# An attention and FP4 FFN layer on one core: last FFN pair tile by tile, reach check behind it, all step orders rewritten

### What is the reference?

```python
q, k, v = heads(Wq), heads(Wk), heads(Wv); k = k / max(norm(k), 1e-12)
rho = (1 - sigmoid(Wl * k + bl)) * sigmoid(Wg * k + bg)
S = rho * S + (1 - rho) * outer(v, k);  y = q @ S          # a scan over the tokens
x = layernorm(x + y @ Wo.T)
def quant(x):                                              # blocks of 16
    scale = max(max(abs(xb)) / 6, 1e-12)
    return GRID[searchsorted(MID, abs(xb / scale))] * sign(xb) * scale
h = silu(quant(x) @ quant(w_gate).T) * (quant(x) @ quant(w_up).T)
x = layernorm(x + quant(h) @ quant(w_down).T)
```

### What was edited?

The last FFN pair (15) is split into its two tiles in every step from silu times up to the store, each with its own PSUM region for maxima and for the down product. judge_reach goes behind the last quantise on VectorE, and count_far behind the last down product into another PSUM region. For pair 14 round_h and quantise_h move from GpSimd to VectorE. The step functions of the attention and the hardware loops of the FFN's first pass are gone: all steps are written out, in new orders on TensorE, ScalarE, VectorE and GpSimd, with a few more waits where the order no longer implies them (norm_k, centre, max_x, pad, max_h). v is still copied from PSUM by VectorE. No other operation is added or dropped. The core of the diff:

```diff
+        ps_last = [ps[:, t, 0:P + 2] for t in range(PT)]
+        last_max = [ps[:, 6 + t, FF:FF + HB // 2] for t in range(PT)]
+        last_inv = [ps[:, 6 + t, FF + NB:FF + NB + HB // 2] for t in range(PT)]
...
-            return isinstance(g, int) and PAIRS - 1 <= g < PAIRS
+            return isinstance(g, int) and PAIRS <= g < PAIRS
+
+        def last_pair(g):
+
+            return isinstance(g, int) and g == PAIRS - 1 and not first_run
...
+                if last_pair(g):
+                    for t in range(PT):
+                        sp.wait_ge(S["normed2"], PAIRS + t)
+                        sp.dma_start(out_d[(PT * g + t) * P:(PT * g + t + 1) * P, :],
+                                     y_out[:, 1, t, :]).then_inc(S["stored_b"], 16)
+                    return
...
-                after(pe, "h_quantised", g + 1)
+                after(pe, "h_quantised", g + 2 if last_pair(g) else g + 1)
...
-                pe.wait_ge(S["siluted"], PAIRS)
-                pe.matmul(ps_g[0:1, 0, 0:1], far[:, :], ones[:, 0:1], start=True, stop=True).then_inc(S["counted"], 1)
-
-            def step(j, p):
...
+            def down_last(t):
+                after(pe, "siluted", PAIRS)
+                after(pe, ("h_copied0", "h_copied1")[t], PAIRS)
+                for c, (at, rows) in enumerate(CH):
+                    pe.matmul(ps_last[t], hqT[0:rows, 1, t, c, :], wdT[0:rows, c, :],
+                              start=(c == 0), stop=False, skip_group_check=True)
+                pe.matmul(ps_last[t][:, 0:P], ident, x1[:, PT * (PAIRS - 1) + t, :], start=False, stop=True,
+                          skip_group_check=True).then_inc(S["down"], 1)
 
...
-            scores(1, 1, 0)
+            q_proj(3, 1)
+            scores(2, 0, 1)
+            k_proj(4, 0)
             o_proj(0, 0)
-            sum_squares(3, 1)
+            sum_squares(4, 0)
+            v_proj(3, 1)
             turn_u(1, 1)
-            v_proj(2, 0)
-            q_proj(3, 1)
-            for j in range(4, GROUPS):
-                step(j, j % 2)
...
             down(13, 1)
+            turn_h0(14, 0)
             turn_h1(14, 0)
-            turn_h0(14, 0)
             down(14, 0)
             turn_h0(15, 1)
             turn_h1(15, 1)
-            down(15, 1)
+            down_last(0)
+            down_last(1)
...
+            def square_last(t):
+                act.wait_ge(S["h_normed"], PAIRS + t)
+                after(act, "h_based", PAIRS - 1)
+                nc.scalar.activation(h_step[:, t], ps_up[1][:, t], ACT.Square, scale=STEP_GAIN).then_inc(S["h_stepped"], 1)
+
+            def base_last(t):
+                after(act, "h_rounded", PAIRS - 1)
+                act.wait_ge(S["h_stepped"], PAIRS + t)
+                nc.scalar.activation(h_magic[:, t], h_step[:, t], ACT.Identity, bias=step_base[:, 0:1]).then_inc(S["h_based"], 1)
+
+            def copy_res_last(t):
+                after(act, "normed2", PAIRS - 2)
+                act.wait_ge(S["down"], PAIRS + t)
+                nc.scalar.copy(res2[:, 1, t], ps_last[t]).then_inc(S["res2_done"], 1)
+
+            def square_res_last(t):
+                act.wait_ge(S["res2_done"], PAIRS + t)
+                nc.scalar.activation(squares[:, t, :], res2[:, 1, t, 0:P], ACT.Square, scale=ROOT_P,
+                                     bias=res2[:, 1, t, P + 1:P + 2],
+                                     accum_out=sum_sq[:, 1, t:t + 1]).then_inc(S["squared2"], 1)
+
+            def norm_out_last(t):
+                after(act, "stored_b", 8 * PAIRS - 16)
+                act.wait_ge(S["shift2_done"], PAIRS + t)
+                nc.scalar.activation(y_out[:, 1, t, :], res2[:, 1, t, 0:P], ACT.Identity, scale=rstd2[:, 1, t:t + 1],
+                                     bias=shift2[:, 1, t:t + 1]).then_inc(S["normed2"], 1)
 
...
+            exp_gam(0, 0)
             exp_lam(0, 0)
-            exp_gam(0, 0)
             copy_q(0, 0)
+            square_k(1, 1)
             log_decay(0, 0)
-            square_k(1, 1)
-            square_w()
             log_ss(1, 1)
             root_k(1, 1)
+            exp_lam(1, 1)
...
+            square_last(0)
             copy_h1(13, 1)
+            norm_out(11, 1, 5)
+            base_last(0)
             square_res(12, 0)
-            norm_out(11, 1, 5)
-            square_h(15, 1)
             copy_res(13, 1)
-            base_h(15, 1)
...
+            copy_res_last(0)
+            square_res_last(0)
+            copy_res_last(1)
+            square_res_last(1)
             norm_out(14, 0, 7)
-            norm_out(15, 1, 7)
+            norm_out_last(0)
+            norm_out_last(1)
...
+            def product_last(t):
+                after(dve, "siluted", PAIRS)
+                after(dve, "upped", PAIRS)
+                v.tensor_tensor(ps_up[1][:, t], silu[:, 1, t], ps_up[1][:, t], ALU.mult).then_inc(S["hidden"], 1)
+
+            def max_last(t):
+                after(dve, "scaled", PAIRS)
+                dve.wait_ge(S["hidden"], PAIRS + t)
+                v.tensor_reduce(last_max[t], blocks(ps_up[1][:, t]), AX.X, ALU.max,
+                                apply_absolute_value=True).then_inc(S["h_amaxed"], 1)
+
+            def pad_last(t):
+                after(dve, "x_normed", PAIRS)
+                after(dve, "h_inverted", PAIRS - 2)
+                dve.wait_ge(S["h_amaxed"], PAIRS + t)
+                v.tensor_scalar(last_inv[t], last_max[t], SIXTH, SCALE_MIN,
+                                ALU.mult, ALU.max).then_inc(S["padded"], 1)
+
+            def scale_last(t):
+                after(dve, "h_quantised", PAIRS - 2)
+                dve.wait_ge(S["h_amaxed"], PAIRS + t)
+                v.tensor_scalar(block_scale[:, 1, half_blocks(t)], last_max[t], -1.0 / 6.0, -SCALE_MIN,
+                                ALU.mult, ALU.min).then_inc(S["scaled"], 1)
+
+            def invert_last(t):
+                after(dve, "h_normed", PAIRS - 1)
+                dve.wait_ge(S["padded"], PAIRS + 2 + t)
+                v.reciprocal(block_inv[:, half_blocks(t)], last_inv[t]).then_inc(S["h_inverted"], 1)
+
+            def norm_last(t):
+                dve.wait_ge(S["scaled"], PAIRS + 2 + t)
+                dve.wait_ge(S["h_inverted"], PAIRS + t)
+                v.tensor_tensor(blocks(ps_up[1][:, t]), blocks(ps_up[1][:, t]), over_blocks(block_inv[:, half_blocks(t)]),
+                                ALU.mult).then_inc(S["h_normed"], 1)
+
+            def sum_last(t):
+                after(dve, "h_rounded", PAIRS - 1)
+                dve.wait_ge(S["h_based"], PAIRS + t)
+                v.tensor_tensor(h_sum[:, t], h_magic[:, t], ps_up[1][:, t], ALU.add).then_inc(S["h_summed"], 1)
+
+            def round_last(t):
+                after(dve, "h_quantised", PAIRS - 1)
+                dve.wait_ge(S["h_summed"], PAIRS + t)
+                v.tensor_tensor(h_round[:, t * FF:(t + 1) * FF], h_magic[:, t], h_sum[:, t],
+                                ALU.subtract).then_inc(S["h_rounded"], 1)
+
+            def quantise_last(t):
+                after(dve, "h_turned1", PAIRS - 2)
+                after(dve, "h_turned0", PAIRS - 2)
+                dve.wait_ge(S["scaled"], PAIRS + 2 + t)
+                dve.wait_ge(S["h_rounded"], PAIRS + t)
+                v.tensor_tensor(blocks(b_q[:, 1, t * FF:(t + 1) * FF]), blocks(h_round[:, t * FF:(t + 1) * FF]),
+                                over_blocks(block_scale[:, 1, half_blocks(t)]), ALU.mult).then_inc(S["h_quantised"], 1)
 
             def step2(j, p, i):
                 o = p ^ 1
...
+            norm_k(0, 0)
             max_w()
-            norm_k(0, 0)
             pad_w()
+            invert_w()
             copy_v(0, 0)
-            invert_w()
-            norm_w()
             scan(0, 0)
             tail(0, 0)
+            norm_k(1, 1)
+            mark(0, 0)
+            middle(0, 0)
             mask(0, 0, 1)
-            middle(0, 0)
...
-            product(15, 1)
-            max_h(15, 1)
+            product_last(0)
+            max_last(0)
+            product_last(1)
+            pad_last(0)
+            max_last(1)
+            scale_last(0)
+            invert_last(0)
+            pad_last(1)
+            norm_last(0)
             sum_h(14, 0)
-            pad(17, 1)
-            scale(17, 1)
-            invert_h(15, 1)
-            norm_h(15, 1)
+            round_h(14, 0)
+            invert_last(1)
+            scale_last(1)
+            quantise_h(14, 0)
+            norm_last(1)
+            sum_last(0)
+            round_last(0)
+            mark(7, 1)
+            quantise_last(0)
+            sum_last(1)
+            round_last(1)
+            quantise_last(1)
             judge_reach()
-            sum_h(15, 1)
-            round_h(15, 1)
-            quantise_h(15, 1)
             tell_far()
...
+            def root_out_last(t):
+                after(pool, "normed2", PAIRS - 2)
+                after(pool, "rstd2_done", PAIRS - 1)
```

(384 more changed lines are left out.)

478 lines of the change are left out of this document (274 added, 204 removed).

### What did one profiled run look like?

The page is one execution under the profiler, slowest core; times in us unless marked ns, Lnnn a source line. Parts: engine busy times, 40 slices in busy tenths (PEclk is TensorE's granted clock), DMA queues, the critical chain, the costliest instruction groups (busy, mean ns, idle before and its releaser), DMA issues.

```text
span 205.5 us, 3869 instructions
## 1 busy us (share of the span) xinstructions
PE 168.9 (82%) x1027; PEld 117.0 (57%) x1027; DVE 175.0 (85%) x464; ACT 161.2 (78%) x351; POOL 116.4 (57%) x147
## 2 busy tenths in 40 slices
PE   7768697999999978497596989998889899898650
PEld 2123364766567657265344666866667677667540
DVE  1399498799999999999949999999999999979800
ACT  2389779989999983943553879999999999989882
POOL 0005826736556472440466758778877787798731
PEclk9999999999999999979759999999999999999997
DMA  6995000000000000000000000000000000000112
GB/s 180 373 298 161 0 3 3 0 0 3 0 2 3 0 3 3 2 0 0 0 0 0 3 0 27 16 11 29 26 26 26 26 26 10 15 29 29 42 36 65
DMA packets 7337, 7.57 MB, mean 37 GB/s; under 512 B 592, under 2 KB 5904, under 8 KB 7184
## 3 DMA queue, kind: packets, MB, share of 16 engines
q1 hardware_dynamic: 6608, 6.46, 10.1%
q10 hardware_dynamic: 704, 0.84, 1.4%
HBM read 5.20 MB, written 2.10 MB: 35 GB/s over the span
## 4 chain that ended last, share of the span: by engine, by line
DVE 33%; PE 32%; issue 18%; ACT 5%; POOL 4%; DMA 3%; SPq 1%; DVEq 1%; ACTq 0%; POOLq 0%
DVE ps L1259 5%; PE ps L453 4%; PE ps L465 3%; PE ps L405 3%; DMA w_raw<-w_up 3%; DVE x_sum L1247 2%; PE ps L367 2%; DVE ps L1263 2%; DVE ps L1212 2%; PE ps L348 2%; DVE ps L1276 2%; PE ps L358 2%; PE ps L353 2%; PE ps L341 2%; DVE cum L1127 2%
## 5 line engine op out<-in xcount | busy, mean ns | idle before, releaser
L496 PE MATMUL ps<-wdT,hqT 128*128 128x130 f32 (+1 forms) x192 | 27.4, 278 | 4.1 <-ACT hqT L791 2.8
L496 PEld LDWEIGHTS ps<-wdT,hqT 128*128 128x128 f32 (+1 forms) x192 | 24.7, 190 | 8.1 <-ACT hqT L786 3.4
L1617 POOL TENSOR_TENSOR h_round<-h_magic,h_sum 128x704 f32<-128x704 f32 x15 | 25.3, 1688 | 5.5 <-DVE h_sum L1282 5.1
L1581 POOL TENSOR_TENSOR log_inv<-log_gates 128x512 f32<-128x512 f32 x8 | 10.2, 1273 | 29.3 <-DVE cum L1127 29.3
L1611 POOL TENSOR_TENSOR b_q<-x_round,block_scale 128x256 f32<-128x256 f32 x16 | 10.1, 631 | 27.2 <-DVE x_round L1253 27.2
L453 PE MATMUL ps<-wgT,xqT 128*128 128x352 f32 x64 | 24.0, 500 | 1.5 <-ACT xqT L765 1.5
L465 PE MATMUL ps<-wuT,xqT 128*128 128x352 f32 x64 | 23.9, 500 | 0.5 <-DVE h_sum L1282 0.5
L1624 POOL TENSOR_TENSOR b_q<-h_round,block_scale 128x704 f32<-128x704 f32 x15 | 20.8, 1386 | 0.2
L465 PEld LDWEIGHTS ps<-wuT,xqT 128*128 128x128 f32 x64 | 13.2, 208 | 8.6 <-issue 3.1
L770 ACT ACTIVATE silu<-ps 128x704 f32<-128x704 f32 x16 | 12.1, 754 | 7.2 <-PE ps L453 6.8
L1259 DVE TENSOR_TENSOR ps<-silu,ps 128x704 f32<-128x704 f32 x16 | 14.2, 890 | 3.8 <-PE ps L465 3.7
(11 more groups left out here) (143 smaller groups left out, 501.7 us busy)
## 6 DMA issues: line engine op xcount, KB each, us to landing
out<-y_out SPq DMA_DIRECT2D x16, 128.0 KB, 1.8
xT<-x_by_feature SPq DMA_DIRECT2D x1, 1536.0 KB, 8.6
xT<-x_by_feature ACTq DMA_DIRECT2D x2, 256.0 KB, 4.8
wqkv<-w_qkv SPq DMA_DIRECT2D x1, 192.0 KB, 3.7
consts<-const SPq DMA_DIRECT2D x1, 192.0 KB, 4.0
w_raw<-w_down ACTq DMA_DIRECT2D x1, 176.0 KB, 4.4
w_raw<-w_up ACTq DMA_DIRECT2D x1, 128.0 KB, 4.2
w_raw<-w_gate SPq DMA_DIRECT2D x1, 128.0 KB, 5.1
```

The source lines that it names most:

```text
L496: pe.matmul(ps_dn[:, t, :], hqT[0:rows, p, t, c, :], wdT[0:rows, c, :], start=(c == 0), stop=False, skip_group_check=True)
L1617: gp.tensor_tensor(h_round[:, :], h_magic[:, :, :].rearrange("p t f -> p (t f)"), h_sum[:, :, :].rearrange("p t f -> p (t f)"), ALU.subtra ...
```

### How fast was the old version?

| what | value |
|---|---|
| time, median of 3 runs | 208.23 us (205.10 to 208.26) |
| the profiled execution's own time | 207.3 us |
| its span | 205.5 us |
| VectorE busy | 175.0 us (85%), 464 instructions |
| TensorE matmul busy | 168.9 us (82%) |
| ScalarE busy | 161.2 us (78%) |
| GpSimd busy | 116.4 us (57%) |
| mean granted TensorE clock | 0.969 |

### Faster or slower?

Slower: a run takes 3.0% more time than it did.

The changed kernel takes 211.85 us (median of 4 runs, 211.16 to 213.11), the kernel before 207.14 us beside it; the ratio is 1.030 with a 95% interval of 1.024 to 1.036. It is slower by 3%, where 203.2 us were predicted.

The account below looks back on a forecast made before the run. The prediction took TensorE and VectorE to bound the kernel, with gains only in the gaps between stages (2 us) and the tail (3 us): 208.2 - 5 = 203.2 us, range 199.5 to 207.0 us.

Parts of the forecast that it names:

- Inside these stretches: Attention (TensorE 15.00, VectorE 14.30 of 15.00 us busy) and FFN (VectorE 19.34 of 20.00): reordering wins almost nothing.
- Fill of the pipeline and hand-over from attention to FFN: Gaps between stages: key projections and norms sent ahead, hand-over rearranged, to win an estimated 2 of 5.3 us of VectorE waits.
- the 2.6 us wait for the key norm: VectorE's one wait for the key norm of an early group, part of the 5.3 us of gaps.
- the hand-over's 2.7 us wait: VectorE's one wait for the matmuls of up before the FFN, part of the 5.3 us of gaps.
- Tail: Kernel's end: last quantise about 0.7 us earlier, one tile instead of two behind it saving some 2.3 us; together 3 us.
- Writing the loop out: Claimed not to shorten the full attention and FFN stretches; no cost was set for it.
- The strongest way to the other side: New orders put a wait of some 0.9 us into each of 8 attention groups, costing 7 us: about 210 us.
- the 8% for slower: Whole kernel: chance 0.08 of slower by over 2%, against 0.52 for faster and 0.40 for within 2%.

### Why was the prediction wrong?

The main cause of the measured outcome (211.85 against 207.14 us) is collisions between VectorE and GpSimd in the attention stage. The new orders place VectorE operations whose operands all lie in SBUF (the normalisation of x, the write, small copies and scales) where GpSimd's operations of 0.7 to 2.7 us run, and each that collides lasts about until GpSimd is done. Ahead of the first FFN product VectorE is busy for 84.1 us, and with GpSimd's attention work cut to one column for 75.2 us: 8.9 us of stretching. With the old orders the two numbers are 77.4 and 74.7, so 2.7 us. With the new attention orders alone the kernel took 213.69 us, against 207.74 beside it; with GpSimd's attention work cut to one column the new and the old orders took the same, 203.53 and 203.49 us, in one run each; with that work put back on scratch tiles that nobody reads, they took 211.91 and 208.79 us.

The traces split the outcome, each share good to about 1 us, since starts in two traces differ by that much anyway. At the product of pair 5 the changed kernel is 2.9 us behind; without GpSimd's attention work the new orders are 1.1 us ahead there, so GpSimd costs 4.0 us. The written-out FFN orders from pair 5 to pair 15 cost 1.5 us more, and the tail gives 0.7 us back.

Point by point:

- "Inside these stretches a new order of the same operations can win almost nothing, because no operation is taken away." This is the step that failed, by its silence on the other side: it took the durations of operations as given, and they depend on what GpSimd does at that moment, as the 8.9 against 2.7 us of stretching show. The trace of the kernel before held the sign: around its first log_inv (GpSimd's sum of the log gates, 1.28 us) a product with an operand in PSUM kept its 0.68 us, while a 128x4 tensor_scalar that met it lasted 0.77 us instead of 0.16. VectorE, busy for 14.30 of 15 us in the attention stage, had room for only 0.7 us per stretch.
- Fill of the pipeline and hand-over from attention to FFN, 2 us to be won: the fill was won (the scan of group 1 came 5.7 us earlier, the 2.6 us wait for the key norm went), and the hand-over's 2.7 us wait became 2.0. Little of it reached the FFN. With GpSimd's attention work cut to one column, the new orders had 4.2 us at the scan of group 1 (20.43 against 24.67), were 0.9 us behind at the first product and 1.1 us ahead at the product of pair 5. So about half of the 2 us was there without collisions, and with them none. That the full engines in between, TensorE and VectorE, swallowed the rest is likely and was not tried.
- Tail, 3 us: 0.7 us came up to the last y_out, and 0.3 us of that went again behind it. The last quantise did not end 0.7 us earlier relative to the pair's first product but 0.2 us later, for the second tile's normalisation stands behind 2.8 us of pair 14's sum, round and quantise, of which the change had brought round and quantise (1.8 us) to VectorE. Behind the quantise 1.0 us was saved, not 2.3: ScalarE took up the second tile's transposed copy only 0.5 us after it was ready, behind pair 14's squares, and the second tile's scale and shift began on GpSimd only 0.5 us after its squares, behind those of the first tile, so that ScalarE stood idle for 0.55 us before the last y_out.
- Writing the loop out was taken as free. In the changed kernel the stretch from pair 5 to pair 15 takes 60.2 us against 58.7; with GpSimd's attention work cut to one column it is 60.1 against 58.7, so this is no effect of the collisions. With the old orders up to pair 5 it is 59.8 us, and then the whole kernel equals the one before (0.998, 0.993 to 1.003). Which of the new FFN orders or waits costs the 1.1 to 1.5 us was not tried.
- The strongest way to the other side named the right stage and nearly the right time (210 us), but that is luck, for its mechanism was another: TensorE waiting in each group because of the new orders themselves. TensorE got its idle time, but because VectorE had become full: between 14 and 97 us it waits longest for VectorE's yT (2.6 us) and res (1.5 us).

The range (to 207.0) and the 8% for slower were too confident for a change that rewrites four orders, when only the sums of busy time had been looked at.

### What carries over to other kernels?

When an order is changed, look not only at who waits for whom but at what VectorE does while GpSimd runs: beside GpSimd's long operations put VectorE operations with an operand in PSUM, or statistics, which kept their times here, and keep copies, tensor_scalars and two-input operations on SBUF tiles away from them. Compare the mean time of the same instruction in two profiles first; a longer mean at the same shape (here 351 to 450 ns and 684 to 927 ns) points to a collision, and busy time then is no lower bound. A gap closed early in a pipeline is worth little when the engines behind it are full: here 4.2 us in the fill had become 1.1 us at FFN pair 5.

### What did the runs show of the hardware?

A 128x16 tensor_scalar lasted 0.71 us instead of 0.13, and a 128x512 write (a scalar_tensor_tensor with both inputs in SBUF) 2.63 us instead of 0.68, ending 0.55 us after GpSimd's operation. A row of four tensor_scalars is not safe by having begun first: GpSimd came in behind the first of them, and four operations of together 1.1 us lasted 2.12. GpSimd's power operation on 128x4 (1.07 us, from 63.96 in the kernel before) did no such harm to four tensor_scalars beside it, which took 1.11 us: how long GpSimd is busy is not the whole measure. The delay seems to go the other way too: the weights' last multiplication on GpSimd took 2.67 us where it met VectorE's centring, and 2.15 us in the kernel before; no run was made for that direction.
